# The causal mask of the rough score maxima, moved from TensorE to VectorE

**Profiler page.** One profiled execution on the slowest core, in us unless ns is written; L12 is line 12 of the kernel. 1 busy time (PEld: TensorE's weight loads), 2 busy tenths in 40 slices (PEclk: granted clock), 3 DMA queues, 4 the chain that ended last, 5 costly groups with the idle time before them and its releaser, 6 DMA issues. The chain is left out here.

```text
span 1335.4 us, 20034 instructions
## 1 busy us (share of the span) xinstructions
PE 1184.3 (89%) x6808; PEld 554.4 (42%) x6819; DVE 819.6 (61%) x1846; ACT 796.1 (60%) x1237; POOL 733.9 (55%) x444
## 2 busy tenths in 40 slices
PE   4988999999998999999999899999999999588820
PEld 3533555444443543434433533333333335266610
DVE  6565677657658765565657775566655516455546
ACT  3634663766664567666666467777777782265532
POOL 0055540564553266666676077878778891435545
PEclk9998999999999999999999999999999999799965
DMA  9035200110111010000011001000000000256744
GB/s 291 22 93 134 75 1 1 54 27 16 26 39 32 8 47 18 11 20 12 16 32 41 13 12 44 25 24 15 10 24 25 24 1 16 63 152 190 184 133 134
DMA packets 63031, 70.27 MB, mean 53 GB/s; under 512 B 10080, under 2 KB 52448, under 8 KB 62816
## 3 DMA queue, kind: packets, MB, share of 16 engines
q1 hardware_dynamic: 56656, 56.26, 14.8%
q0 software_dynamic: 4864, 10.51, 3.4%
q10 hardware_dynamic: 1424, 2.38, 0.7%
HBM read 37.51 MB, written 14.83 MB: 39 GB/s over the span
## 5 line engine op out<-in xcount | busy, mean ns | idle before, releaser
L561 POOL TENSOR_TENSOR D<-D,B 128x1024 f32<-128x1024 f32 (+3 forms) x256 | 513.0, 2004 | 140.8 <-ACT B L753 124.1
L1114 DVE TENSOR_REDUCE mxp<-ps 128x1 f32<-128x512 f32 (+3 forms) x640 | 385.4, 609 | 272.3 <-PE ps L1661 196.5
L753 ACT ACTIVATE B<-ps 128x1024 f32<-128x1024 f32 (+1 forms) x320 | 286.0, 894 | 224.2 <-PE ps L1690 150.6
L1711 PE MATMUL ps<-B,kv 128*64 128x512 f32 (+3 forms) x1280 | 303.2, 553 | 1.9 <-ACT C L640 0.9
L640 ACT ACTIVATE ps<-D 128x1024 f32<-128x1024 f32 (+3 forms) x327 | 288.3, 883 | 24.7 <-DVE D L1130 15.0
L1690 PE MATMUL ps<-A,KTh 128*128 128x512 f16 (+3 forms) x768 | 208.3, 353 | 2.9 <-ACT ps L640 2.9
L554 POOL TENSOR_TENSOR D<-B 128x1024 f32<-128x1024 f32 (+1 forms) x32 | 70.9, 2217 | 228.2 <-ACT B L753 228.2
L1661 PE MATMUL ps<-KTh,A 128*128 128x512 f16 (+3 forms) x384 | 135.7, 356 | 7.5 <-DVE mxp L1114 7.3
L1690 PE MATMUL ps<-A,KTl 128*128 128x512 f16 (+3 forms) x384 | 135.3, 352 | 0.0
L1690 PEld LDWEIGHTS ps<-A,KTh 128*128 128x128 f16 x768 | 63.7, 98 | 97.6 <-issue 51.2
L1711 PEld LDWEIGHTS ps<-B,kv 128*64 128x64 f32 x1280 | 63.7, 134 | 89.4 <-issue 73.8
(11 more groups left out here) (271 smaller groups left out, 1776.8 us busy)
## 6 DMA issues: line engine op xcount, KB each, us to landing
results<-B SPq DMA_DIRECT2D x64, 128.0 KB
xnTl<-in_L_ffn_experts_gate_up SPq DMA_DIRECT2D x16, 256.0 KB, 2.8
A<-in_L_attn_wq SPq DMA_DIRECT2D x4, 768.0 KB, 21.2
B<-in_L_attn_x SPq DMA_DIRECT2D x5, 512.0 KB, 5.8
D<-in_L_attn_wo SPq DMA_DIRECT2D x2, 1024.0 KB, 19.2
A<-C SPq DMA_DIRECT2D x16, 128.0 KB, 2.3
A<-C SPq DMA_DIRECT2D x32, 64.0 KB, 2.0
A<-stg SPq DMA_DIRECT2D x16, 128.0 KB, 2.3
```

The source lines that it names most:

```text
L561: nc.gpsimd.tensor_tensor(acc[:, :, c0:], acc[:, :, c0:], Pr[:, kt % P_RING, :, c0:], ALU.add).then_inc(sum_done, 1)
L753: nc.scalar.activation(Pr[:, kt % P_RING, :, c0:], ps[:, 2 * (kt % ST_RING):2 * (kt % ST_RING) + 2, c0:], ACT.Exp, scale=SM_SCALE).then_in ...
L1114: V.tensor_reduce(mxp[:, s, i4, kc:kc + 1], ps[:, BK_X + j % MX_RING, 0:w], AX.X, ALU.max).then_inc(mx_free, 1)
L1711: ins = T.matmul(ps[LORA * s:LORA * (s + 1), BK_O, c0:], kv[:, kt, 0:LORA], Pr[:, kt % P_RING, s, c0:], start=(kt == 0), stop=(kt == KT - 1))
```

**Starting point.**

- median of 3 runs: 1330.67 us (1329.75 to 1333.64)
- the profiled execution: span 1335.4 us
- TensorE busy: 1184.3 us, 89%
- VectorE busy: 819.6 us, 61%
- ScalarE busy: 796.1 us, 60%
- GpSimd busy: 733.9 us, 55%
- rough products, line 1661: 640, of which 384 in the largest group
- mask products, line 1664: 256, 56.3 us recorded, 220 ns each
- reductions, line 1114: 640, 385.4 us, 609 ns each

**Reference program.**

```python
scores = jnp.einsum('bhqd,bhkd->bhqk', qs, ks_) * scale
causal = jnp.tril(jnp.ones((s, s), dtype=bool))
scores = jnp.where(causal, scores, jnp.finfo(scores.dtype).min)
attn = jax.nn.softmax(scores, axis=-1)
out = jnp.einsum('bhqk,bhkd->bhqd', attn, v)
```

**Change tried.** The mask product on a diagonal block is left out. VectorE reads the bank and a mask row from SBUF, adds them, writes the sum back to the bank and takes the maximum, in one instruction; blocks below the diagonal keep the reduction. The mask row has 512 bfloat16 columns, zeros and then the 128 x 128 mask, and is made once in a part of the constants that is no longer read by then; a unit of width `w` uses its last `w` columns.

```diff
-        identb, mask_qk, mask_kq, negident, zerob, before, onesb = (...)
+        identb, mask_block, mask_kq, negident, zerob, before, onesb = (...)
+        mask_row = c32[:, C_COS + 2 * CQ:C_COS + 2 * CQ + CQ // 2].bitcast(BF16)
+        def mask_qk(w):
+            return mask_row[:, CQ - w:CQ]
...
                 if g == 5:
...
+                    V.memset(mask_row[:, 0:CQ - P].bitcast(F32), 0.0)
+                    link(V.tensor_copy(mask_row[:, CQ - P:], mask_block))
...
+                rough, most = ps[:, BK_X + j % MX_RING, 0:w], mxp[:, s, i4, kc:kc + 1]
                 dve.wait_ge(mx_ready, n0 + j + 1)
-                V.tensor_reduce(mxp[:, s, i4, kc:kc + 1], ps[:, BK_X + j % MX_RING, 0:w], AX.X,
-                                ALU.max).then_inc(mx_free, 1)
+                if kc < qc:
+                    V.tensor_reduce(most, rough, AX.X, ALU.max).then_inc(mx_free, 1)
+                else:
+                    V.tensor_tensor_reduce(rough, rough, mask_qk(w), 1.0, 2 * NEG, ALU.add, ALU.max,
+                                           most).then_inc(mx_free, 1)
...
-                ins = T.matmul(ps[:, b, 0:w], qt(qc, 2 * p + s, 0)[:, i4 * P:(i4 + 1) * P],
-                               KTh[:, kc * CQ:kc * CQ + w], start=True, stop=(kc < qc))
-                if kc == qc:
-                    ins = T.matmul(ps[:, b, w - P:w], identb, mask_qk, start=False, stop=True)
-                ins.then_inc(mx_ready, 1)
+                T.matmul(ps[:, b, 0:w], qt(qc, 2 * p + s, 0)[:, i4 * P:(i4 + 1) * P],
+                         KTh[:, kc * CQ:kc * CQ + w], start=True, stop=True).then_inc(mx_ready, 1)
```

More of the change, by code:

```diff
@@ L192, in attention_moe @@
         tile_id = c32[:, C_TILE:C_END]
-        identb, mask_qk, mask_kq, negident, zerob, before, onesb = (c16[:, i * P:(i + 1) * P] for i in range(7))
+        identb, mask_block, mask_kq, negident, zerob, before, onesb = (c16[:, i * P:(i + 1) * P] for i in range(7))
         of_head = c16[:, 7 * P:]
+        mask_row = c32[:, C_COS + 2 * CQ:C_COS + 2 * CQ + CQ // 2].bitcast(BF16)
+        def mask_qk(w):
+            return mask_row[:, CQ - w:CQ]
         xn2_d = nc.dram_tensor("xn2_rows", (S, E), F32, kind="Internal").ap()
```

**Outcome.** Faster: a run takes 0.79% less time than it did.

The changed kernel takes 1321.76 us (median of 4 runs, 1319.44 to 1323.8) against 1331.12 us for the kernel before beside it: the ratio is 0.9921, with a 95% interval of 0.9898 to 0.9943. That is 9.4 us less. Run again on another occasion it took 1323.38 us against 1332.18, ratio 0.9925 (0.99 to 0.9949), 8.8 us less. The forecast was 1318 us, 13 us less, in a range of 1312 to 1327.

What follows compares the result with a forecast made beforehand. TensorE was taken to bound the kernel through attention, to 1080 us. Removing mask products would save 12.5 us for 228 later ones and up to 1 us for 28 early ones, about 13 us, giving 1318 us (range 1312 to 1327).

Steps and rivals of the forecast that it cites:

- TensorE's stream time: In the attention loop up to 1080 us TensorE sets the pace; removing 256 mask products there saves about 13 us.
- The record of a matmul is not its price: On TensorE each mask product of 128 columns takes about 0.055 us of the stream, not the recorded 0.22 us.
- All 228 later products on the path: The 228 mask products starting after 150 us, where TensorE is full, save 228 x 0.055 = 12.5 us.
- Up to 1 us from the 28 early products: The 28 mask products beside the first projections, where TensorE still has gaps, bring up to 1 us.
- VectorE has room: In attention VectorE, busy about 50 to 80%, can absorb 256 reductions becoming add-and-maximum, some tens of ns more.
- some tens of ns: Extra time that the maximum within VectorE's fused add-and-maximum may add.
- The way to a slower kernel that the forecast named: First query chunk: fused instruction takes twice a reduction, TensorE waits for banks, about 1342 us; slower by over 0.3%: 0.07.

**Why the prediction was right, and where it was too large.**

**The main cause is TensorE's stream time, as forecast.** The kernel got 9.4 us faster (1331.12 to 1321.76) because 256 products of 128 columns left an engine that is busy for 99.7 of 100 us in the attention loop (900 to 1000 us). When zero products of the same size were put back, with VectorE still adding the mask, the kernel took 1331.01 us beside 1332.18 for the kernel before (ratio 0.9994, 0.9974 to 1.0013): the whole gain was gone. In the traces of the two kernels, TensorE's next product starts 0.053 to 0.058 us sooner behind the rough product at 215 of 240 diagonal units (a unit is one rough product with its maximum). So the gain lies in the stream itself and not in an earlier hand-over to VectorE.

**The record of a matmul is not its price: right.** The forecast took 0.055 us from the distance of starts instead of the 0.22 us of the record. Where the products were on the path it came out the same: with VectorE's work equal on both sides, a pair of heads of the first chunk with 8 of them went from 8.90 to 8.45 us, 0.45 / 8 = 0.056 us each. The change itself brought 0.42 us (8.87 to 8.45), as VectorE's longer work takes 0.03 back. The Trainium skill, TensorE: Matmul & The Clock Gate, section "Single matmul latency", gives (398 + 128) / 2.4 = 219 ns for one product of 128 columns, and the record of 219 to 220 ns agrees. The same page of the Trainium skill, section "Back-to-back issue gap", gives 128 / 2.4 + 2.5 = 55.8 ns between starts for isolated products, and the 56 ns measured agree; the about 81 ns that it gives for a stream of weight loads and products is not what this stream shows.

**All 228 later products on the path: this step failed, in its size.** The forecast multiplied 228 by 0.055 to 12.5 us. Inside attention, outside two intervals in which a chunk starts and the clock sometimes falls, six traces give 785.3 to 785.4 us before and 777.2 after, 8.1 us; the start of chunk 1 adds 0.5 us (68.94 to 68.41) where the clock holds. The missing part has places:

- The interval with the last pair of a chunk holds 8 of the products and gained -0.01, -0.01 and 0.20 us instead of 0.45 each, some 1.2 us in all. This pair feeds the next chunk's 16 to 32 units through two banks, and VectorE and TensorE wait for each other there: in the first chunk VectorE is busy for 10.68 of 12.35 us before and 11.03 of 12.36 after. Removing the products alone brought 0.12, 0.23 and 0.33 us, and VectorE's fused work took 0.13, 0.24 and 0.13 back.
- In chunks 1 and 2 an ordinary pair and a pair in which VectorE also rotates the next chunk's queries gained about 0.65 us together (47.62 to 46.97 in chunk 1) instead of 0.9. VectorE's fused work is not the reason: without it the two take 46.96 us. What holds these pairs was not tried.
- The starts of chunks 1 and 2 hold 16 of the products each and gained 0.5 us each instead of 0.9.
- In the last chunk a pair gained 0.40 us instead of 0.45. In six of its pairs the mask product of one unit filled a wait: in one of them, where TensorE waits for ScalarE, the next product starts 0.43 us after the rough one with the mask product and without.

**Up to 1 us from the 28 early products: not shown.** The first sum of a pair came at 145.70, 148.08 and 145.02 us in three traces before and at 146.33, 144.67 and 145.46 after. The means, 146.3 and 145.5, differ by about as much as was forecast, but by less than the traces among themselves.

**VectorE has room: right, in another form than forecast.** The forecast put "some tens of ns" for the maximum into the one instruction. The sum itself costs 9 ns more (699 for 690), but the maximum is read out by an instruction of its own, 142 ns, 256 times. Recorded, that is 36.2 us; VectorE's busy time grew by only 14.1 us, 55 ns for each of the 256, as a read starts before the record of its sum ends. The Trainium skill, VectorE: DVE Perf Modes, section "Two Vector instructions with no wait between them", says that an operation which writes out its accumulator is two instructions; the trace agrees, with 256 reads. On the path they cost only 0.4 to 0.6 us in the first three chunks (519.91 us with the old work and 520.34 with the fused, TensorE's products in both; 513.13 and 513.70 without them). The way to a slower kernel that the forecast named, a fused instruction of twice the time, did not come: 699 ns is no 1380.

So the direction and the range held, and the forecast gain of 13 us was 3.6 us too large against the first comparison and 4.2 against the second.

**What to carry to other kernels.**

Price a product on a full TensorE by the distance of the starts around it, and not by its record, which was four times as long. Then multiply only over the stretches in which that engine alone sets the pace: a pair in which two engines hand two banks back and forth gave little or nothing, though both engines looked merely busy in the totals, and a product that runs ahead of a wait for another engine gave nothing at all. A reduction with an output of its own on VectorE can come with a second, separate read; look for it in the groups before you call the fused form free.

**What was not expected of the hardware.**

The granted clock of TensorE falls to half (0.50, from 212 to 218 us of one trace) for some microseconds where a query chunk starts, in some executions of the same kernel and not in others. At the start of chunk 1 it cost 4.3 us (72.67 us in one trace of the changed kernel, 68.41 in another). Single runs of the changed kernel lay between 1317.73 and 1325.83 us, those of the kernel before between 1328.02 and 1336.61. A difference of a few microseconds is therefore better read from marks inside the trace, which repeat to some hundredths, than from two spans.
